# Four graph layers on one core: one input of VectorE's two-input instructions moves into PSUM in three edge passes

### Which function is being tuned?

```python
# layer 0: maximum of relation-typed messages
agg = segment_max((hw[rel, src] + bias[rel]), dst)
# layer 1: mean of messages
mean = segment_sum(h[src], dst) / counts
# layer 2: attention over edges
e = leaky_relu(el[src] + er[dst]); a = exp(e - segment_max(e, dst)[dst])
out = segment_sum(ft[src] * a / segment_sum(a, dst)[dst], dst)
# layer 3: scores for 4 rules, softmax over (relation, target), then messages
scores = (sum(q[dst] * (k_node[src] + k_rel[edge_type] + bk)) + q[dst] @ v_rule.T) * 128 ** -0.5
attn = softmax of scores within (edge_type, dst)
out = segment_sum(proj[src, edge_type] * attn.mean(-1), dst) + bias
```

### What was edited?

It has three parts.

- First pass: a copy of the iota (0 to 127) is put into a PSUM bank, and the two one-hot comparisons read it there.
- Score pass: the factor 128 ** -0.5 moves into the constants (`scales`, `rules`), so that scores stand ready in PSUM. The maximum, difference and top read them from there; ScalarE's copy (`scout`) serves only the store. The shift of the running maximum by one edge is now a one-column instruction plus a scan over 511 columns. The exponential `a` is written over the scores' bank, and the sums read it there. There are two score banks in place of one, and one `pw` bank in place of two; the stages are in a new order.
- Last pass: the scan `fill` writes over its own PSUM bank in place of `spread`, and the weighted rows are written over the gathered rows' bank in place of `am`.

```diff
     K.quarter = sb(c, "quarter", [P, P])
+    K.scales = sb(c, "scales", [P, P])
...
+            dve.tensor_scalar(K.rules[:, :], K.rules[:, :], float(P) ** -0.5, None, ALU.mult)
...
-        ps = [K.bank(t, f"{name}_ps{n}") for n in range(2 if kind == "gat" else 1)] if fills else None
-        pw = [K.bank(t, f"{name}_pw{n}") for n in range(2)] if kind == "rel" else None
+        ps = [K.bank(t, f"{name}_ps{n}") for n in range(2 if soft else 1)] if fills else None
+        pw = K.bank(t, f"{name}_pw") if kind == "rel" else None
+        piota = K.bank(t, f"{name}_piota") if kind == "max" else None
...
             def turn_first(s):
                 pe.wait_ge(s_in[s.k], 16 * n_in * (s.turn + 1))
-                pe.wait_ge(filled, done(s, NF))
+                if kind == "mix":
+                    pe.wait_ge(filled, done(s, 1))
+                    pe.wait_ge(diffed, done(s, NF))
+                else:
+                    pe.wait_ge(filled, done(s, NF))
...
                 elif kind == "rel":
                     pe.wait_ge(sced, done(s, NS))
+                    pe.wait_ge(summed, done(s, NS))
                     pe.wait_ge(prodded, done(s))
                     pe.wait_ge(hotted, done(s))
-                    pe.matmul(bank[:, :], K.ones[:, :], prod[s.k][:, :], start=True, stop=False)
+                    pe.matmul(bank[:, :], K.scales[:, :], prod[s.k][:, :], start=True, stop=False)
...
-                pe.wait_ge(wided, done(s, 2))
+                pe.wait_ge(wided, done(s, 1))
...
-                run(pe, NB, RING, [(turn_first, 2), (turn, 2), (project, 0), (turn_back, -2), (score, 2)])
+                run(pe, NB, RING, [(turn, 3), (turn_first, 3), (project, 0), (turn_back, -2), (score, 2)])
...
-                dve.tensor_tensor_scan(spread[s.k][:, :], cap[s.k][:, :], pf[s.k % NF][:, :],
-                                       spread[s.prev][:, B - 1:B], ALU.min, ALU.max).then_inc(filled, 1)
+                out = pf[s.k % NF] if kind == "mix" else spread[s.k]
+                carry = pf[s.prev % NF] if kind == "mix" else spread[s.prev]
+                dve.tensor_tensor_scan(out[:, :], cap[s.k][:, :], pf[s.k % NF][:, :],
+                                       carry[:, B - 1:B], ALU.min, ALU.max).then_inc(filled, 1)
...
+            def running_max_rel(s):
+
+                dve.wait_ge(sced, done(s))
+                dve.wait_ge(weighed, done(s, 1))
+                dve.wait_ge(s_in[s.k], 16 * n_in * (s.turn + 1))
+                dve.tensor_tensor(mprev[s.k][:, 0:1], o[s.prev][:, B - 1:B], cap[s.k][:, 0:1],
+                                  ALU.min).then_inc(edged, 1)
+                dve.wait_ge(edged, done(s))
+                dve.tensor_tensor_scan(mprev[s.k][:, 1:B], ps[s.k % NS][:, 0:B - 1], cap[s.k][:, 1:B],
+                                       mprev[s.k][:, 0:1], ALU.max, ALU.min).then_inc(maxed, 1)
+
+            def difference_rel(s):
+                dve.wait_ge(maxed, done(s))
+                dve.wait_ge(relued_a, done(s, RING))
+                dve.tensor_tensor(d[s.k][:, :], ps[s.k % NS][:, :], mprev[s.k][:, :],
+                                  ALU.subtract).then_inc(diffed, 1)
...
-                dve.tensor_tensor(o[s.k][:, :], sc[:, here(s)], mprev[s.k][:, :], ALU.max).then_inc(weighed, 1)
+                dve.tensor_tensor(o[s.k][:, :], ps[s.k % NS][:, :], mprev[s.k][:, :],
+                                  ALU.max).then_inc(weighed, 1)
...
-                dve.tensor_tensor_scan(ss[s.k][:, :], grow[s.k][:, :], a[s.k][:, :],
+                weights = ps[s.k % NS] if kind == "rel" else a[s.k]
+                dve.tensor_tensor_scan(ss[s.k][:, :], grow[s.k][:, :], weights[:, :],
...
-                dve.tensor_tensor(onelo[s.k][:, :, :], K.iota[:, :].unsqueeze(1).to_broadcast([P, T, P]),
+                dve.tensor_tensor(onelo[s.k][:, :, :], piota[:, 0:P].unsqueeze(1).to_broadcast([P, T, P]),
...
-                dve.tensor_tensor(d[s.k][:, :], scr[s.k][:, :], spread[s.k][:, :], ALU.subtract).then_inc(diffed, 1)
+                dve.tensor_tensor(d[s.k][:, :], scr[s.k][:, :], pf[s.k % NF][:, :], ALU.subtract).then_inc(diffed, 1)
...
-                dve.tensor_tensor(am[s.k][:, :], pg[s.k % NG][:, :], at[s.k][:, :], ALU.mult).then_inc(weighed, 1)
+                dve.tensor_tensor(pg[s.k % NG][:, :], pg[s.k % NG][:, :], at[s.k][:, :], ALU.mult).then_inc(weighed, 1)
...
-                dve.tensor_tensor_scan(o[s.k][:, :], keep[s.k][:, :], am[s.k][:, :],
+                dve.tensor_tensor_scan(o[s.k][:, :], keep[s.k][:, :], pg[s.k % NG][:, :],
...
-                run(dve, NB, RING, [(running_max, 0), (fill, 2), (difference, 0), (key_query, 2), (one_hot, 2),
-                                    (sum_weights, -1), (top, 0)])
+                run(dve, NB, RING, [(running_max_rel, 0), (difference_rel, 0), (top, 0), (fill, 2), (key_query, 2),
+                                    (one_hot, 2), (sum_weights, 0)])
...
-                    act.wait_ge(diffed, done(s, RING))
-                    act.wait_ge(maxed, done(s, RING - 1))
-                    act.wait_ge(weighed, done(s, RING))
-                    if s.k == RING - 1:
-                        act.wait_ge(last, s.turn + 1)
                     act.wait_ge(s_sc[s.k], 16 * s.turn)
-                    act.activation(sc[:, 1 + B * s.k:1 + B * (s.k + 1)], ps[s.k % NS][:, :], ACT.Copy,
-                                   scale=float(P) ** -0.5).then_inc(sced, 1)
+                    act.activation(scout[s.k][:, :], ps[s.k % NS][:, :], ACT.Copy).then_inc(sced, 1)
...
-                act.activation(a[s.k][:, :], a[s.k][:, :], ACT.Exp, scale=-1.0).then_inc(exped, 1)
+                if kind == "rel":
+                    act.wait_ge(weighed, done(s))
+                    act.wait_ge(sced, done(s))
+                weights = ps[s.k % NS] if kind == "rel" else a[s.k]
+                act.activation(weights[:, :], a[s.k][:, :], ACT.Exp, scale=-1.0).then_inc(exped, 1)
```

### What did one profiled run look like?

The page is one execution under the profiler, slowest core; times in us unless marked ns, Lnnn a source line. Parts: engine busy times, 40 slices in busy tenths (PEclk is TensorE's granted clock), DMA queues, the critical chain, the costliest instruction groups (busy, mean ns, idle before and its releaser), DMA issues. The chain is left out here.

```text
span 13464.2 us, 179167 instructions
## 1 busy us (share of the span) xinstructions
PE 7812.7 (58%) x32597; PEld 5034.8 (37%) x32597; DVE 8548.6 (63%) x12005; ACT 4795.7 (36%) x9290; POOL 9955.9 (74%) x8654
## 2 busy tenths in 40 slices
PE   6444444433333346666666667777777766666662
PEld 3333333333333224444444334444444424344441
DVE  5444444422222259999999657787788726666667
ACT  0111111211111135555555445555555542222223
POOL 1777776677777568888888558888888867777775
PEclk9555555555555568888888889898989887777776
DMA  7555555666666435555555578888888878888885
GB/s 250 128 127 127 126 127 122 183 184 184 184 185 184 113 106 139 138 139 139 138 139 139 173 233 246 245 253 251 250 253 254 249 266 233 238 238 241 240 243 148
DMA packets 3139828, 2543.07 MB, mean 189 GB/s; under 512 B 599380, under 2 KB 2750680, under 8 KB 3139736
## 3 DMA queue, kind: packets, MB, share of 16 engines
q1 hardware_dynamic: 1685048, 1038.24, 27.6%
q10 hardware_dynamic: 1176576, 930.34, 20.8%
q0 software_dynamic: 278112, 573.54, 17.5%
HBM read 1371.79 MB, written 1169.10 MB: 189 GB/s over the span
## 5 line engine op out<-in xcount | busy, mean ns | idle before, releaser
L554 POOL DMA_INDIRECT e_g<-table,e_ix x6272 | 7509.0, 1197 | 2215.7 <-issue 1846.3
L574 PE MATMUL e_pg<-ident,e_g 128*128 128x128 f32 x7840 | 1752.4, 364 | 3651.4 <-DMA e_g<-table,e_ix 2813.0
L574 PEld LDWEIGHTS e_pg<-ident,e_g 128*128 128x128 f32 x7840 | 1185.4, 184 | 4115.7 <-issue 1992.0
L849 ACT ACTIVATE e_out<-e_po 128x512 f32<-128x512 f32 x1960 | 1156.3, 590 | 3671.9 <-PE e_po L609 3579.4
L658 DVE TENSOR_TENSOR_SCAN e_spread<-e_capr,e_spread,e_pf 128x512 f32<-128x512 bf16 x1176 | 1494.2, 1271 | 1007.6 <-PE e_pf L581 967.3
L554 POOL DMA_INDIRECT e_g<-table_rel,e_ix x1568 | 1655.4, 1056 | 506.2 <-issue 438.7
L609 PE MATMUL e_po<-ident,e_o 128*128 128x128 f32 x7840 | 1666.1, 353 | 18.0 <-ACT e_out L852 8.6
L609 PEld LDWEIGHTS e_po<-ident,e_o 128*128 128x128 f32 x7840 | 1332.0, 190 | 611.2 <-issue 575.4
L736 DVE TENSOR_TENSOR_SCAN e_o<-e_keepr,e_o,e_pg 128x512 f32<-128x512 bf16 x392 | 501.6, 1279 | 1465.5 <-PE e_pg L574 1465.5
L736 DVE TENSOR_TENSOR_SCAN e_o<-e_capr,e_o,e_pg 128x512 f32<-128x512 bf16 x392 | 501.5, 1279 | 1050.8 <-PE e_pg L574 1009.3
L591 PE MATMUL e_ps<-e_gs,left 128*128 128x512 f32 x784 | 514.8, 743 | 900.0 <-DVE e_spread L658 896.6
(11 more groups left out here) (175 smaller groups left out, 12694.0 us busy)
## 6 DMA issues: line engine op xcount, KB each, us to landing
rows<-e_out ACTq DMA_DIRECT2D x1176, 256.0 KB
e_first<-first_rows SPq DMA_DIRECT2D x1176, 256.0 KB
e_capr<-cap SPq DMA_DIRECT2D x1568, 128.0 KB
rows_rel<-e_out ACTq DMA_DIRECT2D x392, 512.0 KB
rows_gat<-e_out ACTq DMA_DIRECT2D x392, 264.0 KB
table_rel<-n_wide ACTq DMA_DIRECT2D x200, 512.0 KB
e_g<-table,e_ix POOLq DMA_INDIRECT x6272
e_keepr<-keep SPq DMA_DIRECT2D x784, 128.0 KB
```

The costliest lines, as they stand in the source:

```text
L554: pool.indirect_dma_start(g[s.k][:, j, :], None, table, bass.IndirectOffsetOnAxis(ix[s.k][:, j:j + 1], 0)).then_inc(s_g[s.k], 16)
L574: ins = pe.transpose(bank[:, j * P:(j + 1) * P], g[s.k][:, j, :], K.ident[:, :])
L849: ins = act.activation(out[s.k][:, :, 0:P], po[0][:, :].rearrange("p (t f) -> p t f", f=P), ACT.Copy)
```

### How long did it take before?

| what | value |
|---|---|
| measured time, median | 13474.55 us |
| profiled execution, span | 13464.2 us |
| GpSimd busy | 9955.9 us (74%) |
| VectorE busy | 8548.6 us (63%) |
| TensorE busy | 7812.7 us (58%) |
| ScalarE busy | 4795.7 us (36%) |
| gathers of the first four passes (L554) | 6272 of mean 1197 ns |
| gathers of the last pass (L554) | 1568 of mean 1056 ns |
| DMA, mean over the span | 189 GB/s |

### Faster or slower?

The edit saved 3.6% of the run time.

The changed kernel takes 12990.78 us (median of four runs, 12986.51 to 12992.79), the kernel before beside it 13472.49 us; the ratio is 0.9643 with a 95% interval of 0.9632 to 0.9655. That is 482 us less, where 304 were forecast. The profiled execution took 12991.1 us.

The account below looks back on a forecast made before the run. Held gathers on GpSimd, which never rests, bound the edge passes; afterwards a loop bounds the score pass. 13474 less 65 (first), 150 (last) and 90 (score pass) gives about 13170 us, range 12860 to 13380.

Parts of the forecast that it names:

- the hold: First, score and last pass: gathers under VectorE instructions with two SBUF inputs are held; one input in PSUM should end it.
- what bound the score pass before: Score pass before: gathers, one every 1.80 us, make a block 7.21 us, though VectorE is busy only 5.76.
- the first pass: First edge pass: a gather every 1.295 us falls to 1.25, over 1568 gathers, 65 us less.
- the last pass: Last edge pass: a gather every 1.37 us falls to 1.25, up to 190 us less, 150 taken because of DMA share.
- the score pass, 90 us forecast: Score pass: 6.9 us a block against 7.21, so 120 us less, cut to 90 for some blocks at the lower clock.
- a loop: Score pass: sums, score matmuls, ScalarE's copy and exponentials, then next sums, limit a block to 6.9 us.
- the handoffs: Score pass loop: passing work between its steps was estimated at some 0.7 us a block.
- blocks at TensorE's lower clock: Score pass: some blocks run at the lower clock, so the gain was taken as 90 us, not 120.
- the loop at 1.2 GHz: Score pass, strongest way to slower: scores take 4.56 us, a block 9.2, about 14040 us in all; slower had chance 0.07.
- the place of the operand: First, score and last pass: moving one of two SBUF inputs into PSUM was to free the held gathers.

### Why was the prediction right in direction and short in size?

**The main cause.** GpSimd's gathers (its indirect DMAs) were held while VectorE worked on two SBUF inputs, and the change ended the hold: 307 of the 488 us by which the three passes became shorter came out of the score pass, where the mean gather fell from 1504 to 944 ns. Most of that hold was made at one place: between 8300 and 10000 us, the 231 gathers issued while VectorE summed the exponentials took 2.79 to 3.75 us each, and they make 504 of the 526 us that the 940 gathers there took above 0.944 us each. That the hold is the cause, and that the gain needs no new order of that pass, is shown by two runs of the kernel before. With two waits more between VectorE's instructions and everything else as it was, the kernel took 13027.25 us, 0.9669 of the time; with only the sums' exponentials moved into PSUM, 12914.86 us, 0.9588. And an extra VectorE instruction in the sum pass, added to the changed kernel, made that pass 40 us longer with two SBUF inputs than with one in PSUM.

The Trainium skill, page "SBUF — State Buffer", section "SBUF: two separate sides", states that VectorE and GpSimd share one pair of SBUF ports, as an exclusive lock, also when VectorE has two SBUF inputs and GpSimd reads SBUF. By that rule the trace agrees: gathers of the sum pass reach 1471 ns beside the extra instruction with two SBUF inputs and stay within 961 with one in PSUM. A gather reads its indices from the SBUF tile `ix`. The same section has the lock held for the whole instruction, the other side waiting. By that a gather issued under the sums would go on when they end; measured, in the kernel before, one issued 0.36 us before their end lasted 2.89 us and ended 0.75 us after the running maximum, the second instruction behind them. Nor did VectorE wait for a gather in its turn: of the 392 extra instructions with two SBUF inputs 300 started while a gather was under way, with a mean of 669 ns and a longest of 717, against 666 and 668 with one input in PSUM. In both the measurement decides.

**Right: what bound the score pass before.** The forecast read from the trace that the gathers set the pass, one every 1.80 us, and not VectorE. It held: when only the hold was shortened, a block followed four times the gather and its gap, from 7.20 to 6.09 and 5.81 us.

**Right: the first pass.** Forecast 65 us less, measured 71. The forecast's own figures, a gather every 1.295 us before and every 1.25 us after, 1568 times, give 71; the 65 is a slip.

**Too high: the last pass.** Forecast 150 us less, measured 110. The hold went (gathers from a mean of 1060 to 944 ns, 0.116 us times 1568, or 182 us), but GpSimd now waits longer for the index loads: 74.8 us over 1232 gathers in place of 29.1 over 1239, some 58 us over the pass. That leaves 124 of the 182, near the 110. Why the loads came later in relation to the gathers was not tested. Before, from 11200 to 12900 us, and after, from 10900 to 12500:

```profile
L554 POOL DMA_INDIRECT e_g<-table_rel,e_ix x1239 | 1313.6, 1060 | 387.1 <-issue 348.6 <-DMA e_ix<-idx 29.1 <-PE e_pg L574 9.5
...
L560 POOL DMA_INDIRECT e_g<-table_rel,e_ix x1232 | 1162.4, 944 | 438.5 <-issue 347.5 <-DMA e_ix<-idx 74.8 <-PE e_pg L580 16.2
```

**The failed step: the score pass, 90 us forecast, 307 measured.** The forecast saw that the change closes a loop from the sums over the score matmuls, the copy and the exponentials to the next sums, and that this loop and not the gathers would set the pass. The loop is there: with ScalarE's exponentials put ahead of its copy the kernel took 12915.78 us, 0.9573 of the time before, and the pass 85 us less. Its sum was mis-sized: sums, matmuls and ScalarE came as forecast (1.28, 2.28 and 2.65 us), but the handoffs, for which 0.7 us stood as an estimate, took 0.10 + 0.11 + 0.03 = 0.24. That makes 6.45 us a block, not 6.9, some 176 us over 392 blocks. The 30 us taken off the gain for blocks at TensorE's lower clock were wrong too: the granted clock in the pass rose from 0.90 to 1.00, the 2.4 GHz level, and TensorE, which had waited 361 of 2200 us for the gathers, waited 0.8 of 1700. So the loop at 1.2 GHz, the forecast's way to a slower kernel, didn't come about. The two errors together are 206 of the 217 us that the forecast of this pass fell short. TensorE's wait for the gathers, before and after:

```profile
L574 PE MATMUL e_pg<-ident,e_g 128*128 128x128 f32 x1220 | 219.9, 310 | 361.2 <-DMA e_g<-table,e_ix 360.9
...
L580 PE MATMUL e_pg<-ident,e_g 128*128 128x128 f32 x1060 | 174.1, 287 | 0.8 <-DMA e_g<-table,e_ix 0.8
```

**Not seen: how the hold was made.** The forecast held the place of the operand to be what the score pass needed. With the running maximum, the difference, the top and the sums reading SBUF alone again, but in the new order, the kernel took 13042.23 us, ratio 0.9664 against 0.9643 for the change, with overlapping intervals. In the new order, with its second score bank, most of the hold was gone by itself: the mean gather was 1076 ns. That it does so by the waits between its instructions fits its timeline and the run with two waits more in the old order, but in the new order it was not tested by itself. Place or gaps, either cuts the hold. In the old order the gathers keep setting the pace even so, with VectorE close behind: a block takes four times the gather and its gap, 6.09 us with two waits more and 5.81 with one operand moved. In the new order the loop takes over, and part of the gain is given back: with the old order and one operand moved, the pass is 2270.6 us, with the change 2508.3. Of these 238 us the loop accounts for 85, as the run with the exponentials ahead of the copy shows. Of the other 152, VectorE's own work is a likely part: it is busy 5.96 us a block with the exponentials ahead of the copy and 5.69 in the old order with one operand moved.

**Open.** Why a held gather gets in at some borders between VectorE instructions and not at others. In the first pass of the kernel before, two comparisons of SBUF tiles run into each other, and yet a gather held under the first got in at its end:

```profile
1511.31 0.67 DVE L719 TENSOR_TENSOR e_onelo<-iota,lo 128x512 bf16<-128x512 bf16 x1
1511.64 1.15 POOL L554 DMA_INDIRECT e_g<-table,e_ix  x1 [0.30 <-issue]
1511.89 0.57 DVE L721 TENSOR_TENSOR e_onehi<-iota,hi 128x400 bf16<-128x400 bf16 x1
```

The gather ends at 1512.79, 0.81 us after the first comparison and 0.33 after the second. That a gap lets gathers in is shown in the score pass; that a missing gap always keeps them out is not. The two waits there were tried together, and not one by one.

### What carries over to other kernels?

Where GpSimd issues indirect DMAs back to back, compare their mean by pass with a pass in which VectorE has no instruction with two SBUF inputs; here what lay above it was hold, and it counted in full where GpSimd never rested. Before operands are moved, try a wait between VectorE instructions that run into each other, or move the one operand under which the held gather is issued: here 447 and 560 us, against 482 for the large change. And when a bank is reused for a later result, add up the loop that this closes and read its handoffs from the trace rather than guess them: here 0.24 us in place of 0.7.

### What did the runs show of the hardware that was not expected?

- A hold can last through several VectorE instructions: 2.89 us, and up to 3952 ns in the stretch from 8300 to 10000 us, with no single VectorE instruction over 1.28 us. With two waits between them the longest was 1911 ns.
- Of the two engines, VectorE shows hardly any cost: the added maximum with two SBUF inputs has a mean of 669 ns and a longest of 734, with one in PSUM 666 and 668.
- Two waits, which delay the engine that executes them, made the kernel 3.3% faster: VectorE, which they delayed, had been busy for 1354 of 1700 us in that pass, and GpSimd, which they freed, had waited for other engines and for loads in only 22 of them.
